# One function table in the first norm, weights loaded during it, and a state-selection pattern built small and widened by a copy

### Which function is being tuned?

```python
def first_layer(x, ...):                      # x: 4 x 1024 x 128
    xn = _layernorm(x, norm_w, norm_b)        # eps 1e-5, over 128 features
    x_in, z = split(xn @ in_proj_w.T, 2)      # 2 x 256 features
    x_act = silu(causal_conv(x_in, conv_w, 4 taps) + conv_b)
    x_ssm = x_act @ x_proj_w.T                # 1 step, 16 B and 16 C rows
    delta = softplus(x_ssm[..., :1] @ dt_w.T + dt_b)
    # for every token: h = h * exp(-delta) + B * x_act ; y = sum over 16 states of h * C
    return (y * silu(z)) @ out_proj_w.T + x
...
def second_layer(x1, ...):                    # depthwise conv, 8 step rows, decay exp(delta * A) per state
```

### Which lines change?

The norm asks once for a function table that holds both the log and the exponential. Loading the first layer's weights moves into the norm's block, behind the norm's own vector, which is no longer loaded a second time. GpSimd makes a 96 x 32 pattern `pick` instead of the 96 x 4096 one, and ScalarE widens it to `select` with one copy whose input repeats every column 128 times. TensorE waits for that copy only before the first matmul that uses `select`; it is no longer part of `setup`. In the second layer the weights are loaded where they were.

```diff
--- before.py
+++ after.py
@@ -132,7 +132,7 @@
                 act.activation(X[:, g * CH:g * CH + CH], bank[g % 2][:, :], ACT.Copy).then_inc(kept, 1)
 
 
-def norm_all(nc, sem, ln, X, out, vec, mean_w, eps, vectors, banks, mem):
+def norm_all(nc, sem, ln, X, out, vec, mean_w, eps, vectors, banks, mem, load_weights):
 
     chunks = TOKENS // CH
     mean_bank, var_bank = banks
@@ -145,6 +145,7 @@
         @block.sync
         def _(sp):
             sp.dma_start(vec[:, :], vectors).then_inc(loaded, 16)
+            load_weights(sp)
             sp.wait_ge(loaded, 16)
 
         @block.tensor
@@ -162,6 +163,7 @@
 
         @block.scalar
         def _(act):
+            act.preload_act_table_set("natural_log_exp_and_others")
             for c in range(chunks):
                 norm_squares(act, ln, c, buf[c % 2][0][:, :], buf[c % 2][1][:, :])
                 if c >= 2:
@@ -222,6 +224,7 @@
         a_log = None if first else sb("a_log", [P, DB, STATES])
         a_neg = None if first else sb("a_neg", [P, DB, STATES])
         select = sb("select", [LOW, 2 * STATES, P], BF16)
+        pick = sb("pick", [LOW, 2 * STATES], BF16)
         ln2_buf = [sb(f"ln2_{k}", [P, CH]) for k in ("cent", "cent_sq", "log", "rstd")]
         x_in = sb("x_in", [P, DB, TAPS - 1 + SEQ])
 
@@ -282,24 +285,12 @@
         out_ready = sem(f"{name}_out_ready")
         res_ready = sem(f"{name}_residual_ready")
         done = sem(f"{name}_chunk_done")
-        LOADS = 16 * (9 if first else 7)
-        SETUP = 3 if first else 12
+        LOADS = 16 * (8 if first else 7)
+        SETUP = 2 if first else 11
         source = X if first else X1
         x_op = X1
         PRE = 9
-        if first:
-            norm_all(nc, sem, ln1, X, X1, vec, mean_w, eps, w["vectors"], [b_bank, y_bank], mem)
-        block = mem.enter_context(nc.Block())
-
-        def at(b, half, per, k):
-
-            return b * (HALVES * per) + (half * per + k)
-
-        def cols(b, half):
-            return bass.ds(b * SEQ + half * CH, CH)
-
-        @block.sync
-        def _(sp):
+        def load_weights(sp):
             sp.dma_start(w_in[:, :], w["in_proj"]).then_inc(loaded, 16)
             if first:
                 for k in range(TAPS):
@@ -310,7 +301,24 @@
             sp.dma_start(w_x[:, :, :], w["x_proj"].rearrange("(e p) r -> p e r", p=P)).then_inc(loaded, 16)
             sp.dma_start(w_dt[LOW:rows, :], w["dt"]).then_inc(loaded, 16)
             sp.dma_start(w_out[:, :, :], w["out_proj"].rearrange("(e p) o -> p e o", p=P)).then_inc(loaded, 16)
-            sp.dma_start(vec[:, :], w["vectors"]).then_inc(loaded, 16)
+            if not first:
+                sp.dma_start(vec[:, :], w["vectors"]).then_inc(loaded, 16)
+
+        if first:
+            norm_all(nc, sem, ln1, X, X1, vec, mean_w, eps, w["vectors"], [b_bank, y_bank], mem, load_weights)
+        block = mem.enter_context(nc.Block())
+
+        def at(b, half, per, k):
+
+            return b * (HALVES * per) + (half * per + k)
+
+        def cols(b, half):
+            return bass.ds(b * SEQ + half * CH, CH)
+
+        @block.sync
+        def _(sp):
+            if not first:
+                load_weights(sp)
 
         def schedule(eng, body):
 
@@ -427,6 +435,7 @@
             pe.wait_ge(setup, SETUP)
             for k in range(STATES):
                 pre(0, 0, k)
+            pe.wait_ge(select_step, 5)
             spread(0, 0, 0, False)
             spread(0, 0, 1, False)
             schedule(pe, body)
@@ -533,6 +542,8 @@
                             act.wait_ge(h_ready, at(b, half, 2 * STATES, 2 * s + d + 1))
                             act.activation(carry[:, s, d:d + 1], h[:, s % 2, d, CH - 1:CH], ACT.Copy).then_inc(carried, 1)
 
+            act.wait_ge(select_step, 4)
+            act.activation(select[:, :, :], pick[:, :].unsqueeze(2).to_broadcast([LOW, 2 * STATES, P]), ACT.Copy).then_inc(select_step, 1)
             if not first:
                 act.wait_ge(loaded, LOADS)
                 act.activation(a_neg[:, :, :], a_log[:, :, :], ACT.Exp).then_inc(setup, 1)
@@ -558,12 +569,11 @@
 
             pool.memset(x_in[:, :, 0:TAPS - 1], 0.0).then_inc(setup, 1)
 
-            pool.memset(select[:, :, :], 0.0).then_inc(select_step, 1)
+            pool.memset(pick[:, :], 0.0).then_inc(select_step, 1)
             for k in range(3):
                 pool.wait_ge(select_step, k + 1)
-                pool.affine_select(out=select[:, :, :], in_=select[:, :, :], pattern=[[-1, 2 * STATES], [0, P]],
-                                   compare_op=ALU.not_equal, fill=1.0, base=-2 * STATES * k,
-                                   channel_multiplier=1).then_inc(setup if k == 2 else select_step, 1)
+                pool.affine_select(out=pick[:, :], in_=pick[:, :], pattern=[[-1, 2 * STATES]], compare_op=ALU.not_equal, fill=1.0,
+                                   base=-2 * STATES * k, channel_multiplier=1).then_inc(select_step, 1)
             schedule(pool, body)
 
         @block.vector
```

### What did one profiled run look like?

One profiled execution on the slowest core, in us unless ns is written; L12 is line 12 of the kernel. 1 busy time (PEld: TensorE's weight loads), 2 busy tenths in 40 slices (PEclk: granted clock), 3 DMA queues, 4 the chain that ended last, 5 costly groups with the idle time before them and its releaser, 6 DMA issues. The chain is left out here.

```text
span 6415.0 us, 168706 instructions
## 1 busy us (share of the span) xinstructions
PE 5582.1 (87%) x68448; PEld 2964.3 (46%) x68448; DVE 4269.9 (67%) x6118; ACT 3930.9 (61%) x7279; POOL 3112.6 (49%) x2540
## 2 busy tenths in 40 slices
PE   6888899979996777659999999999899999999997
PEld 2333333333332222225555555555555555555654
DVE  3989311156674998977776677776677767677775
ACT  4433344426664565547777777777777777777776
POOL 2555100030002444456666666666666666666664
PEclk8999899979998788789999999999999999999998
DMA  0000000011000000022223222222222232222222
GB/s 23 1 0 0 27 0 0 0 43 21 15 8 4 0 1 0 0 95 61 61 62 84 58 58 74 71 59 57 79 60 62 61 84 57 59 74 68 59 62 61
DMA packets 180525, 267.98 MB, mean 42 GB/s; under 512 B 40960, under 2 KB 67279, under 8 KB 178895
## 3 DMA queue, kind: packets, MB, share of 16 engines
q1 hardware_dynamic: 179790, 257.63, 15.3%
HBM read 42.99 MB, written 12.78 MB: 9 GB/s over the span
## 5 line engine op out<-in xcount | busy, mean ns | idle before, releaser
L1861 POOL TENSOR_TENSOR d_units<-d_rotated,d_inverse_norms 128x512 f32<-128x512 f32 x768 | 966.9, 1283 | 1089.3 <-ACT d_inverse_norms L2138 1089.3
L2289 DVE TENSOR_TENSOR d_rotated<-d_p_bank,d_rotary 128x1024 f32<-128x1024 f32 x768 | 940.7, 1225 | 810.7 <-ACT d_squares L2120 697.8
L1909 PE MATMUL d_p_bank<-d_w_qkv,d_x 128*128 128x512 f32 x2304 | 1208.4, 613 | 71.0 <-DMA d_w_qkv<-in_d_wqkv 39.2
L2120 ACT ACTIVATE d_squares<-d_p_bank 128x512 f32<-128x512 f32 x768 | 825.1, 1074 | 365.2 <-PE d_p_bank L1909 364.5
L1854 POOL TENSOR_TENSOR d_rotated<-d_rotated 128x512 f32<-128x512 f32 x768 | 966.7, 1273 | 152.4 <-DVE d_rotated L2289 152.0
L557 POOL TENSOR_TENSOR c_state_times_c<-c_state,c_c_rows 128x512 f32<-128x512 f32 x256 | 347.1, 1377 | 407.6 <-DVE c_state L658 328.8
L1921 PE MATMUL d_t_bank<-ident,d_units 128*128 128x128 f32 x3072 | 422.6, 277 | 119.7 <-ACT d_q_turned L2147 89.2
L1921 PEld LDWEIGHTS d_t_bank<-ident,d_units 128*128 128x128 f32 x3072 | 341.7, 141 | 391.3 <-issue 259.8
L1383 ACT ACTIVATE q_probs<-q_t_bank 128x512 f32<-128x512 f32 (+3 forms) x768 | 341.6, 491 | 242.8 <-PE q_t_bank L1276 173.4
L1458 DVE TENSOR_REDUCE q_piece_max<-q_s_bank 128x1 f32<-128x512 f32 (+3 forms) x608 | 375.5, 658 | 171.3 <-PE q_s_bank L1249 82.4
L2292 DVE TENSOR_REDUCE d_square_sums<-d_squares 128x8 f32<-128x512 f32 x768 | 487.5, 676 | 0.0
(11 more groups left out here) (344 smaller groups left out, 10331.1 us busy)
## 6 DMA issues: line engine op xcount, KB each, us to landing
d_v_windows<-d_v SPq DMA_DIRECT2D x1152, 128.0 KB, 2.4
d_v_windows<-d_v SPq DMA_DIRECT2D x768, 64.0 KB, 2.0
d_w_qkv<-in_d_wqkv SPq DMA_DIRECT2D x36, 256.0 KB, 4.7
q_q_all<-q_parts_dram SPq DMA_DIRECT2D x128, 64.0 KB
rotary_of_layers<-d_rotated SPq DMA_DIRECT2D x5, 1024.0 KB, 3.9
d_rotary<-rotary_of_layers SPq DMA_DIRECT2D x10, 512.0 KB, 4.5
q_parts_dram<-q_q_parts SPq DMA_DIRECT2D x8, 384.0 KB, 10.0
d_w_o<-in_d_wo SPq DMA_DIRECT2D x6, 512.0 KB, 6.3
```

The lines of the kernel that those rows point to most:

```text
L1861: pool.tensor_tensor(unit_qk[:, n, :, :].rearrange("p h d -> p d h"), rot[:, n, 0, :].rearrange("p (d h) -> p d h", h=8), inv_n[:, 8 * n:8 ...
L1909: pe.matmul(p_b[n % 2][:, :], lhsT=xs[i % 2][:, :], rhs=w_qkv[:, n * LANES:n * LANES + LANES], start=True, stop=True).then_inc(proj, 1)
L2120: act.activation(sq[:, n % 2, :].rearrange("p (h d) -> p d h", h=8), p_b[n % 2][:, :].rearrange("p (d h) -> p d h", h=8), ACT.Square).then ...
L2289: dve.tensor_tensor(out, x, turn, ALU.mult).then_inc(rope_ready, 1)
```

### How fast was the old version?

| what | value |
|---|---|
| time, median of three runs | 6421.09 us (6418.64 to 6422.05) |
| the profiled execution's time, its span | 6416.75 us, 6415.0 us |
| granted TensorE clock, whole span | 0.944 |
| granted clock 0 to 14 us, 14 to 21, 21 to 28, 40 to 52, 52 to 67 | 1.00, 1.00, 0.76, 0.76, 0.52 |
| function-table loads in the first norm | 16 (8 on L78, 8 on L80), 1.283 us each |
| loads of L78 that began without a wait | the first two, at 17.07 and 21.54 us |
| squares, log, exponential of one chunk on ScalarE | 0.615, 0.687, 0.629 us |
| variance matmul near the end of the norm | 2.07 us |
| GpSimd: 128 x 128 selection for the identity | 0.29 us |
| ScalarE: plain evictions of 512 columns; activations of 1024 | 0.60 us; 1.06 us |
| first layer: last weight landed | 74.25 us |
| one diagonal product on VectorE, shortest, median, longest | 0.274, 0.276, 3.856 us |
| clock row of the page, 40 slices of 160 us | 6 to 9 tenths, mostly 8 or 9 |

### What did the forecast say?

Two start-up stretches of serial work, overlapped by nothing else, were taken to bound the kernel where the change acts. Gains of 18 + 3 + 13.8 + 9 = 44 us, rounded down to 43, gave 6378 us, range 6368 to 6389.

### What happened to the run time?

New time over old: 0.9938, so faster.

The changed kernel took 6378.52 us (median of six runs, 6373.26 to 6380.49); the kernel before, in six runs beside it, 6416.94 us (6410.5 to 6422.05). The ratio is 0.9938, 95% interval 0.9928 to 0.9948: faster by 33 to 46 us. The profiled execution took 6380.49 us, span 6378.8 us, mean granted clock 0.948 (before 0.944).

The account below looks back on a forecast made before the run.

Parts of the forecast that it names:

- 18 us for the loads: First norm: one table removes 2.56 us in each of six later chunks, about 1.4 in each of the first two.
- The clock's term: First norm: denser chain may keep the full clock longer, 2.2 us wait nearer 1.1; 3 of a possible 7 us counted.
- The first layer's start: First state-space layer: TensorE starts 0.3 us after the norm instead of waiting 15.56 us; net gain 13.8 us.
- The copy in front of the first eviction on ScalarE: First state-space layer: 4096 columns cost about 3.8 us, ending 4.9 us after the norm; gate's table load 1.4 us later.
- The second layer's start: Second state-space layer: eight diagonal products take 2.2 us instead of 11.47, TensorE starts near 2004.7 instead of 2013.79; gain 9 us.
- The step that was incomplete: Whole kernel: start-up gains of 18 + 3 + 13.8 + 9 = 44 us, rounded down to 43 for overheads.
- The rival, a slower kernel through a lower clock elsewhere: Elsewhere: two more 160 us slices at 0.7 instead of 0.9 cost 92 us, about 6470 us; chance of slower 0.02.

### Why was the prediction right?

The prediction was 6378 us, the measurement 6378.52. That the totals agree so closely is in part luck: the forecast took 43 us off 6421.09, the measurement came out 38.4 below 6416.94, the median of the kernel before in the runs beside it. The main cause: two start-up stretches of serial work, which nothing else covered, became 47.6 us shorter between the profiled executions of the two kernels (in the first stretch 23.7 us in the norm and 14.1 in the start of the state-space layer behind it, in the second 9.8 at the start of the other state-space layer), of which 33 to 46 us showed in the time.

- **The norm: 18 us for the loads and 3 for the clock were forecast; 23.7 came.** Each of the later chunks paid two loads of 1.28 us in a chain that nothing else overlaps. With two more matmuls a chunk, whose result nothing reads, the clock held in most chunks, and such a chunk took 5.70 us with all loads in place; with one table at the same clock it takes 3.15: the loads are worth 2.55 a chunk, and the rest of the old 6.65 is the clock. By the starts of the squares, six chunks gave 2.56 each for the loads and the first two 1.4 each, in all 18.1 as forecast; 0.2 us of the 23.7 were there before the first chunk, and the other 5.4 are the clock's: about 0.93 in each of the last five chunks and 0.7 in the second, whose variance matmul took 1.92 us before and 1.12 after. The clock's term was the one sized too small, by about 2.4. The table alone, with nothing else of the change, shortened the norm by 22.7 us. The Trainium skill, "ScalarE: Activation LUTs", section "Table sets: the hidden batching unit", says that log and exponential share one set, so that one load serves both; the trace agrees, with one load at 13.90 us and none after it in the norm.
- **The first layer's start: 13.8 us were forecast, 14.1 came** (13.2 in a second execution, where the projections ran at a lower clock). TensorE starts 0.31 us after the norm, as forecast. The copy in front of the first eviction on ScalarE was put at 3.8 us and 1.4 us of delay; it took 3.62 and delayed the convolution by 1.13 us (7.48 us behind the first projection, before 6.35). With the small pattern but weights loaded after the norm, the last load ended the wait, 7.40 us after the norm; so the pattern alone gives 8.2 us and early weights 6.0 more. With early weights, the large pattern and only the wait for it moved, 11.7 us came: most of the pattern's price here was the place of the wait.
- **The second layer's start: 9 us were forecast, 9.8 came, for the reason given.** The prediction said that the eight diagonal products on VectorE took 11.5 us because GpSimd's selections ran beside them. With the large pattern built as before and only the wait for it moved, they again took 11.32 us and the gain of this layer was zero; with the small pattern they take 1.66, also where the first layer's weights were loaded late as before. Loads cannot be the reason: the products begin only when the last load has landed. The Trainium skill, "SBUF — State Buffer", section "Who interferes with whom", says that VectorE's tensor-scalar operation can enter a mode in which it contends with GpSimd for a port pair, and that the one that issues first holds the pair for its whole instruction. The trace agrees: in the kernel before three of the eight products were held, for up to 3.86 us (a selection takes 3.83), and each ended 0.08 us after a selection did; with GpSimd idle each took 0.28.
- **The step that was incomplete: the forecast carried what is saved at the starts to the end almost whole** (44 us, less 1 for overheads). The starts gave 47.6, and 48.8 with what the stages between them moved, 4 to 5 more than the sum; but 36.2 were left at the end of the profiled pair, and 38.4 and 40.5 in the medians of two timed comparisons. So the close hit is partly two errors that cancel. About 1.5 us went in the second layer in both profiled executions of the changed kernel. The rest went after the local layers began, where no line differs: that stretch took 3632.3 us in the kernel before, the shortest of eight traces, and 3643.4 in the changed one; in a second execution of the changed kernel it took 3636.5, and 3632.8 to 3643.7 in the others. A loss of 10 us at every execution is therefore refuted. A smaller one is open: the changed kernel still led by 47.3 and 45.3 us as that stretch began, so by the timed medians some 5 to 9 us were lost behind it (an estimate that takes the one trace of the kernel before as typical), and one trace of the kernel before and two of the changed one, against a spread of 11 us, cannot tell whether the change causes it.
- **The rival, a slower kernel through a lower clock elsewhere** (6470 us, 2 in 100), did not come: the mean granted clock was 0.948 against 0.944. (In the clock row of the page before, the slices have 7 to 9 tenths, none has 6.)

### What carries over to other kernels?

In a serial chain, count every piece that nothing overlaps once per round: a table load behind the wait costs its full time each round, and taking it out can give a second gain, when TensorE then comes round sooner and keeps its clock (here about 0.9 us a chunk). A start-up wait is set by the slowest of its conditions, so price the next slowest before counting the gain (here the weights, at 7.4 us of 15.6). A large GpSimd fill or selection can also hold up VectorE's small operations, so moving the wait for its result may not be enough: it gave 11.7 of 14.1 us in one layer here and nothing in the other, where making the pattern small gave 9.8. What is saved at a start is safe to count only up to the spread of what follows: here the last 3.6 ms alone took 3632 to 3644 us in eight traces with the same code.

### What did the runs show of the hardware?

- A VectorE operation on 128x2 elements that began with a GpSimd fill of 96x4096 in bfloat16 (3.51 us, it only writes) took 3.53 us and ended with it, in the one trace where the two met; by itself that operation takes 0.17.
- A change of table cost 1.28 us in the chain and no more (2.55 us for two in one chunk). The Trainium skill, "ScalarE: Activation LUTs", section "What ACT_TABLE_LOAD costs", adds a drain of about 1.38 us to each change of set; by that figure the norm would have gained some 19 us more (an estimate, for the 14 loads that stood in the chain). No such drain shows here: the first log of the kernel before ended at 19.06 us and the next load began at 19.07. The measurement decides.
- Two more matmuls a chunk, whose result nothing reads, raised the mean granted clock of the norm from 0.73 to 0.88 and still let it dip in two chunks; with one table and fewer matmuls in a shorter time it stayed at 1.00 to 35 us. The mean does not price the chain: with the weights loaded early but the tables loaded as before it was 0.50 from 28 to 67 us, against 0.52 to 0.81 in the kernel before, and the later chunks took 6.65 us all the same, since in both the variance matmul, the one in the chain, took 2.07.
- ScalarE's copy with every column repeated 128 times was no slower than an ordinary one: 4096 columns in 3.62 us, where 0.60 us for 512 columns and 1.06 for 1024 give 3.8 by a straight line.
